# An FFN with fp32 weights on eight cores: w1 brought in by single blocks of 128 hidden units into four buffers, and its narrow last block taken in one pass of weights

**Profiler page.** How to read it: one execution, slowest core, us unless ns; L and a number is a source line. 1 busy time by engine, 2 the same in 40 slices (tenths; PEclk the granted TensorE clock), 3 DMA queues, 4 the chain that set the end, 5 groups by cost and what they waited for, 6 DMA issues and landing times.

```text
span 2086.9 us, 30643 instructions; the slowest of 8 cores (2064.8 to 2086.9 us)
## 1 busy us (share of the span) xinstructions
PE 1781.4 (85%) x10744; PEld 847.0 (41%) x10944; DVE 932.2 (45%) x1689; ACT 857.7 (41%) x1477; POOL 843.6 (40%) x892
## 2 busy tenths in 40 slices
PE   3799999846578778999999999767778899999998
PEld 1355555422234334444444444334434344444443
DVE  1377777625557773222211212657774222223324
ACT  1478888725457663222111101556664121112211
POOL 2667777718967661110000014977771120001100
PEclk9899999968889888999999999988989999999999
DMA  9734454693786876684025441686775774017713
GB/s 174 187 73 92 90 88 89 95 108 82 83 114 99 89 99 102 107 125 59 11 36 71 69 81 30 78 100 108 104 93 104 115 116 69 27 25 152 144 61 101
DMA packets 359155, 190.44 MB, mean 91 GB/s; under 512 B 284204, under 2 KB 333868, under 8 KB 359008
## 3 DMA queue, kind: packets, MB, share of 16 engines
q1 hardware_dynamic: 294656, 99.91, 30.9%
q0 software_dynamic: 64352, 88.56, 25.9%
HBM read 167.40 MB, written 16.78 MB: 88 GB/s over the span
## 4 chain that ended last, share of the span: by engine, by line
PE 62%; DMA 20%; POOL 5%; DVE 4%; ACT 3%; issue 3%; SPq 3%; POOLq 0%; ACTq 0%; DVEq 0%
PE pX L1022 9%; PE pJ L814 9%; PE pJ L1022 6%; DMA h2B<-x_sb 5%; DMA i_pt<-i_p 5%; DMA w1bf<-w1p 4%; DMA o_pt<-o_p 4%; PE pJ L1003 4%; PE pJ L1002 3%; PE pX L1003 3%; PE pS L1003 3%; PE tbf L1003 3%; PE tr L1002 3%; PE pS L1002 3%; PE pX L1002 3%
## 5 line engine op out<-in xcount | busy, mean ns | idle before, releaser
L562 POOL DMA_DIRECT2D w1bf<-w1p x72 | 55.5, 772 | 587.9 <-PE tbf L1003 564.7
L930 PE MATMUL pJ<-i_wqkv,i_xT 128*128 128x512 bf16 x738 | 191.1, 404 | 30.5 <-DVE i_xT L1378 12.1
L1022 PE MATMUL pX<-w2bf,geglu 128*128 128x512 bf16 (+1 forms) x859 | 197.6, 380 | 1.4 <-issue 0.2
L1467 DVE SCALAR_TENSOR_TENSOR geglu<-pX,b1a_sb,gelu 128x512 bf16<-128x512 f32 x88 | 62.0, 746 | 266.1 <-PE pX L1003 266.1
L1210 ACT ACTIVATE gelu<-pJ,b1g_sb 128x512 f32<-128x512 f32 x88 | 55.7, 684 | 291.0 <-PE pJ L1003 291.0
L1210 ACT ACTIVATE gelu<-pS,b1g_sb 128x512 f32<-128x512 f32 (+1 forms) x88 | 55.7, 683 | 241.1 <-PE pS L1003 241.1
L1002 PE MATMUL pJ<-ln2T,w1bf 128*128 128x512 bf16 x336 | 132.3, 394 | 19.0 <-DMA w1bf<-w1p 17.0
L1003 PE MATMUL pJ<-ln2T,w1bf 128*128 128x512 bf16 x352 | 138.5, 393 | 3.6 <-DVE x_sb L1400 2.9
L1003 PE MATMUL pX<-ln2T,w1bf 128*128 128x512 bf16 x352 | 133.4, 379 | 0.7
L1003 PE MATMUL tbf<-ln2T,w1bf 128*128 128x512 bf16 (+1 forms) x352 | 133.4, 379 | 0.6
L1003 PE MATMUL pS<-ln2T,w1bf 128*128 128x512 bf16 (+1 forms) x352 | 133.4, 379 | 0.6
(11 more groups left out here) (176 smaller groups left out, 3840.4 us busy)
## 6 DMA issues: line engine op xcount, KB each, us to landing
w1bf<-w1p POOLq DMA_DIRECT2D x36, 1024.0 KB, 10.4
w2bf<-w POOLq DMA_DIRECT2D x42, 256.0 KB, 11.5
x_scratch<-x_sb POOLq DMA_DIRECT2D x16, 512.0 KB, 4.0
x1b<-x_scratch SPq DMA_DIRECT2D x16, 512.0 KB, 4.8
h2B<-x_sb SPq DMA_DIRECT2D x32, 254.0 KB
out<-x_sb SPq DMA_DIRECT2D x15, 512.0 KB, 2.9
i_wqkv<-wqkv POOLq DMA_DIRECT2D x16, 384.0 KB, 14.2
x_sb<-x POOLq DMA_DIRECT2D x1, 4096.0 KB, 84.1
```

The costliest lines, as they stand in the source:

```text
L562: pool.dma_start(bass.AP(FB[l].w1[n % 2], j * 512, [[4096, 128], [512, nj], [1, gw]]), bass.AP(dram[f"w1p{l}"].tensor, j * 2 * HID * 128 + ...
L930: last = pe.matmul(ps[:], B.xT[e % 2][:, x:x + 128], B.wqkv[:, o:o + INNER], start=(j == 0), stop=(j == 7))
L1022: last = pe.matmul(ps[:, 0:512], B.gg[0:kw, (ii * NHT + kk) * 128:(ii * NHT + kk) * 128 + 128], B.w2[0:kw, kk * D + n * 512:kk * D + n * 5 ...
L1467: dve.scalar_tensor_tensor(out, HB[ht % 2][2 + half][0:ow, :].rearrange("p (t k) -> p t k", t=4), b1a[l][0:ow, ht:ht + 1], B.gl[half][0:ow ...
```

**Timings so far.**

| | before |
|---|---|
| time, median of 3 runs | 2087.56 us (2083.96 to 2088.21) |
| span of the profiled execution, slowest core (core 6) | 2086.9 us |
| spans of the 8 cores in it | 2064.8 to 2086.9 us |
| TensorE busy with matmuls | 1781.4 us (85%) |
| VectorE, ScalarE, GpSimd busy | 932.2, 857.7, 843.6 us |
| mean granted TensorE clock, core 6 | 0.940 |
| chain that ended last: TensorE / DMA | 62% / 20% |
| in that chain, DMA of w1 | 4% |
| w1 loads on the page | x36 of 1024 KB, 10.4 us to landing |

**Task.**

```python
HID = 2730            # int(1024 * 4 * 2 / 3)
h = layernorm(shift_token(x)) * lg + lb      # [2048, 1024]
h = h @ w1 + b1                              # w1 [1024, 2 * HID]
a, g = split(h, 2, axis=-1)
x = x + (a * gelu(g)) @ w2 + b2              # w2 [HID, 1024]
```

**Change tried.** Four buffers of one block each take the place of two of two blocks, in the same space. A load waits for the block four before it. In HBM each block now lies whole, 8 KB in a row for each partition (before, a row of the load was 2 KB). In the last block the 42 value units and the 42 gate units lie in one block of weights, values from column 0 and gates from column 64; a single run of 8 weight blocks gives both in one PSUM bank per half, and ScalarE and VectorE read the gate from partitions 64 and up and the value from partition 0. For that block gelu waits for the same signal as the value.

```diff
+PACK = 64 + HID_LAST
...
-        din(f"w1p{l}", (D, 2 * HID))
+        din(f"w1p{l}", (NHT, 128, 2048))
...
-            w1=[ar(f"w1bf{l}_{i}", (128, 4096), BF16, w1 + i * 8192) for i in range(2)],
+            w1=[ar(f"w1bf{l}_{i}", (128, 2048), BF16, w1 + i * 4096) for i in range(4)],
...
-    w1_off = []
-    pos = 0
-    for m in range(NHT):
-        aw = min(128, HID - m * 128)
-        w1_off.append((pos, aw))
-        w1_off.append((pos + aw, aw))
-        pos += 2 * aw
-    NG = (2 * NHT + 3) // 4
-
-
-    w1_loads, total = [], [0, 0]
-    for n in range(4 * NG):
-        total[n % 2] += 8 if n % (2 * NG) < 2 else 1
-        w1_loads.append(total[n % 2])
-
-    def lanes(grp):
-        return [w1_off[grp * 4 + k][1] for k in range(4) if grp * 4 + k < 2 * NHT]
+    def width(ht):
+        return 128 if ht < NHT - 1 else HID_LAST
+
+    def w1_stride(ht):
+
+        return 256 if ht < NHT - 1 else 128
+
+
+    w1_loads, total = [], [0, 0, 0, 0]
+    for n in range(4 * NHT):
+        total[n % 4] += 4 if n % (2 * NHT) < 4 else 1
+        w1_loads.append(total[n % 4])
...
-        def load_w1(l, tc, grp, j=0, nj=8):
-            n = (l * 2 + tc) * NG + grp
-            if n >= 2:
-                pool.wait_ge(fP_a, (n - 2) // NG * NHT + 2 * ((n - 2) % NG) + 2)
-            gw = sum(lanes(grp))
-            pool.dma_start(
-                bass.AP(FB[l].w1[n % 2], j * 512, [[4096, 128], [512, nj], [1, gw]]),
-                bass.AP(dram[f"w1p{l}"].tensor, j * 2 * HID * 128 + w1_off[grp * 4][0],
-                        [[2 * HID, 128], [2 * HID * 128, nj], [1, gw]])).then_inc(D_w1[n % 2], 16)
+        def load_w1(l, tc, ht, a=0, z=4):
+
+            n, k = (l * 2 + tc) * NHT + ht, 2 * w1_stride(ht)
+            if n >= 4:
+                pool.wait_ge(fP_a, n - 3)
+            pool.dma_start(FB[l].w1[n % 4][:, a * k:z * k], dram[f"w1p{l}"][ht][:, a * k:z * k]).then_inc(D_w1[n % 4], 16)
...
-                load_w1(l, 0, k // 8, k % 8, 1)
+                load_w1(l, 0, k // 4, k % 4, k % 4 + 1)
...
-            for grp in range(2, NG):
-                load_w1(l, 0, grp)
-                if grp < 10:
-                    load_w2(l, 2 + 2 * grp, 4 + 2 * grp)
-                if grp in (3, 7):
-                    ln_root(l, 8 + (grp - 3) // 2)
-                    ln_root(l, 9 + (grp - 3) // 2)
+            for ht in range(4, NHT):
+                load_w1(l, 0, ht)
+                if ht < 20:
+                    load_w2(l, ht + 2, ht + 3)
+                if ht in (7, 15):
+                    ln_root(l, 8 + (ht - 7) // 4)
+                    ln_root(l, 9 + (ht - 7) // 4)
             load_w1(l, 1, 0)
+            load_w1(l, 1, 1)
             ln_root(l, 12)
             ln_root(l, 13)
-            load_w1(l, 1, 1)
+            load_w1(l, 1, 2)
+            load_w1(l, 1, 3)
             ln_root(l, 14)
             ln_root(l, 15)
-            for grp in range(2, NG):
-                load_w1(l, 1, grp)
-                if l and grp < 10:
-                    last_root(grp - 2)
+            for ht in range(4, NHT):
+                load_w1(l, 1, ht)
+                if l and ht % 2 == 0 and ht < 20:
+                    last_root(ht // 2 - 2)
...
-                n, m, ow = c * NG + ht // 2, c * NHT + ht, w1_off[2 * ht][1]
-                off = sum(lanes(ht // 2)[:2 * (ht % 2)])
+                m, kw = c * NHT + ht, w1_stride(ht)
                 gate0, gate1, val0, val1 = HB[ht % 2]
-                if ht % 2 == 0:
-                    pe.wait_ge(D_w1[n % 2], 16 * w1_loads[n])
+                pe.wait_ge(D_w1[m % 4], 16 * w1_loads[m])
                 if ht == 0 and tc == 0:
                     pe.wait_ge(*it_done["h", l, 1, 3])
                 if ht == 0 and tc:
@@ -996,11 +989,22 @@
                     pe.wait_ge(fV_x, 16 * c)
                 if m >= 2:
                     pe.wait_ge(fV_gg, 2 * (m - 1))
-                for o, b0, b1, done in ((off + ow, gate0, gate1, fP_g), (off, val0, val1, fP_a)):
+                if ht == NHT - 1:
+
                     for j in range(8):
-                        blk = B.w1[n % 2][:, j * 512 + o:j * 512 + o + ow]
-                        pe.matmul(b0[0:ow, :], blk, B.ln2T[:, j * 1024:j * 1024 + 512], start=(j == 0), stop=(j == 7))
-                        last = pe.matmul(b1[0:ow, :], blk, B.ln2T[:, j * 1024 + 512:j * 1024 + 1024],
+                        blk = B.w1[m % 4][:, j * kw:j * kw + PACK]
+                        first = pe.matmul(gate0[0:PACK, :], blk, B.ln2T[:, j * 1024:j * 1024 + 512],
+                                          start=(j == 0), stop=(j == 7))
+                        last = pe.matmul(gate1[0:PACK, :], blk, B.ln2T[:, j * 1024 + 512:j * 1024 + 1024],
+                                         start=(j == 0), stop=(j == 7))
+                    first.then_inc(fP_g, 1)
+                    last.then_inc(fP_a, 1)
+                    continue
+                for o, b0, b1, done in ((128, gate0, gate1, fP_g), (0, val0, val1, fP_a)):
+                    for j in range(8):
+                        blk = B.w1[m % 4][:, j * kw + o:j * kw + o + 128]
+                        pe.matmul(b0, blk, B.ln2T[:, j * 1024:j * 1024 + 512], start=(j == 0), stop=(j == 7))
+                        last = pe.matmul(b1, blk, B.ln2T[:, j * 1024 + 512:j * 1024 + 1024],
                                          start=(j == 0), stop=(j == 7))
                     last.then_inc(done, 1)
...
+                ow, m, g0 = width(ht), c * NHT + ht, 64 * (ht == NHT - 1)
+                act.wait_ge(fP_a if g0 else fP_g, m + 1)
                 for half in range(2):
                     if m:
                         act.wait_ge(fV_gg, 2 * m - 1 + half)
-                    act.activation(FB[l].gl[half][0:ow, :], HB[ht % 2][half][0:ow, :], AF.Gelu,
-                                   bias=b1g[l][0:ow, ht:ht + 1]).then_inc(fA_g, 1)
+                    act.activation(FB[l].gl[half][0:ow, :], HB[ht % 2][half][g0:g0 + ow, :], AF.Gelu,
+                                   bias=b1g[l][g0:g0 + ow, ht:ht + 1]).then_inc(fA_g, 1)
...
+                ow, m, v = width(ht), c * NHT + ht, 2 * (ht < NHT - 1)
                 dve.wait_ge(fP_a, m + 1)
                 for half in range(2):
                     dve.wait_ge(fA_g, 2 * m + half + 1)
                     out = B.gg[0:ow, half * 4 * NHT * 128:(half + 1) * 4 * NHT * 128].rearrange(
                         "p (t k) -> p t k", t=4)[:, :, ht * 128:ht * 128 + 128]
-                    dve.scalar_tensor_tensor(out, HB[ht % 2][2 + half][0:ow, :].rearrange("p (t k) -> p t k", t=4),
+                    dve.scalar_tensor_tensor(out, HB[ht % 2][v + half][0:ow, :].rearrange("p (t k) -> p t k", t=4),
...
+        w1p = np.zeros((NHT, 128, 2048), f)
         b1av = np.zeros((128, NHT), f)
         b1gv = np.zeros((128, NHT), f)
-        pos = 0
         for m in range(NHT):
-            aw = min(128, HID - m * 128)
-            b1av[0:aw, m] = b1p[pos:pos + aw]
-            b1gv[0:aw, m] = b1p[pos + aw:pos + 2 * aw]
-            pos += 2 * aw
+            a, aw = m * 128, min(128, HID - m * 128)
+            n, g, gp = (256, 128, 0) if aw == 128 else (128, 64, 64)
+            blk = np.zeros((128, 8, n), f)
+            blk[:, :, 0:aw] = w1[:, a:a + aw].reshape(8, 128, aw).transpose(1, 0, 2)
+            blk[:, :, g:g + aw] = w1[:, HID + a:HID + a + aw].reshape(8, 128, aw).transpose(1, 0, 2)
+            w1p[m, :, 0:8 * n] = blk.reshape(128, 8 * n)
+            b1av[0:aw, m] = b1[a:a + aw]
+            b1gv[gp:gp + aw, m] = b1[HID + a:HID + a + aw]
```

More of the change, by code:

```diff
@@ L242, in build @@
     D_x1 = [sem("D_x1_0"), sem("D_x1_1")]
-    D_wqkv, D_woi, D_w2, D_w1 = sem("D_wqkv"), sem("D_woi"), sem("D_w2"), [sem("D_w1_0"), sem("D_w1_1")]
+    D_wqkv, D_woi, D_w2, D_w1 = sem("D_wqkv"), sem("D_woi"), sem("D_w2"), [sem(f"D_w1_{i}") for i in range(4)]
     D_rot = [sem("D_rot_0"), sem("D_rot_1")]
@@ L1204, in ffn @@
             for ht in range(NHT):
-                ow, m = w1_off[2 * ht][1], c * NHT + ht
-                act.wait_ge(fP_g, m + 1)
+                ow, m, g0 = width(ht), c * NHT + ht, 64 * (ht == NHT - 1)
+                act.wait_ge(fP_a if g0 else fP_g, m + 1)
                 for half in range(2):
@@ L1564, in _prep_host @@
         b1 = inputs["L0_ffn_b1"][l]
-        perm = []
-        for m in range(NHT):
-            aw = min(128, HID - m * 128)
[L1568 to L1572, removed]
+        w1p = np.zeros((NHT, 128, 2048), f)
         b1av = np.zeros((128, NHT), f)
         b1gv = np.zeros((128, NHT), f)
-        pos = 0
         for m in range(NHT):
-            aw = min(128, HID - m * 128)
-            b1av[0:aw, m] = b1p[pos:pos + aw]
-            b1gv[0:aw, m] = b1p[pos + aw:pos + 2 * aw]
-            pos += 2 * aw
+            a, aw = m * 128, min(128, HID - m * 128)
[6 more added lines that the diff above has]
+            b1gv[gp:gp + aw, m] = b1[HID + a:HID + a + aw]
         qs = inputs["L0_ffn_q_scale"][l]
```

**After the run.** Faster: a run takes 0.83% less time than it did.

| | before | after |
|---|---|---|
| time, median of 8 runs | 2085.1 us | 2067.6 us |
| ratio | | 0.9917, 95% interval 0.9898 to 0.9936 |
| span of the profiled execution | 2086.9 us | 2067.3 us (that execution took 2068.88 us) |
| spans of its 8 cores | 2064.8 to 2086.9 us | 2048.4 to 2067.3 us |

The kernel is 17.5 us faster, where about 36 us were forecast. Two of the eight runs after (2264 and 2283 us) had one die at a lower clock, and the ratio leaves them out.

What follows compares the result with a forecast made beforehand. It took TensorE to set the pace in the FFN passes, held up by late w1. Narrow block 14 us plus waits up to 27 us made 41 us, taken as 36 us: 2052 us, range 2040 to 2074.

Steps and rivals of the forecast that it cites:

- The narrow block: Last block of each of four FFN passes: 16 of 32 matmuls go, 3.5 us each pass, 14 us, all on the chain.
- the later gelu: Last block: gelu and product start later, but the w2 stage has 21 other blocks, 4.6 us of matmuls, ahead of it.
- The waits of TensorE for w1: FFN passes: five waits for late w1, 7.9 us in layer 0 and 9.0 us in layer 1, gone or nearly so.
- 10 us of lower clock behind them: After each w1 wait, matmuls follow by 0.43 us for some 4 us: estimated 2 us more each, 10 us in all.
- The other side of the forecast: First passes: single loads landing no sooner than pairs pace 36 blocks, 126 us more, about 2173 us; slower given 0.04.
- waits gone, so 27 us gained: FFN passes: loads now have three blocks, about 20.7 us, at half the size, so waits vanish: up to 27 us.
- The reason given for the late w1: Layer 0's first pass: w2 loads share the queue; a late load took 16.9 us against 13.8 us from two blocks.
- The allowance of 5 us: Whole kernel: 41 us taken as 36 us, since the slowest core counts and others may have lost less at waits.

**Why the prediction had the direction right and the gain twice too large.**

The main cause of the measured 17.5 us (2085.1 to 2067.6 us): the change removed 16 matmuls from each of four passes and all of TensorE's waits for w1, about 40 us, but its whole rows in HBM made the w1 packets four times as large, which delayed another DMA on one of the same engines, and 15.5 us of the 40 came back as a new wait and the lower clock behind it. 2.4 us more came back at the program's end, and 5 us in the attention, unexplained. With everything else of the change kept and packets of 1 KB, the first passes took 148.9 and 150.1 us instead of 154.8 and 159.7 us, and the kernel about 2050 us.

Point by point, by medians over the cores:

1. The narrow block was forecast at 3.5 us in each of four passes, 14 us, all on the chain. Right: alone it took 4.1, 3.6, 3.2 and 3.6 us from the passes, 14.5 us. The shorter last block also hides the later gelu, as was said, behind the 21 blocks of w2.

2. The waits of TensorE for w1, 17 us and 10 us of lower clock behind them, were forecast to go. They went: no core waited for w1 any more, and against the narrow block alone, single loads in four buffers with 1 KB packets took 12.9 and 12.5 us from the two first passes, 25.4 us against the forecast of 27. The other side of the forecast, loads that land no sooner than the 10.4 us of a pair and so set the pace, did not come: a single load landed in 6.5 us (median).

3. The step that failed is the sum, "waits gone, so 27 us gained": it gave the larger rows no price, and they cost 15.5 us in the first passes. The DMA that copies the shifted features for the layernorm, 127 rows of 2 KB, runs on one DMA engine and takes turns there with w1, packet for packet. Before, a w1 packet took 96 ns in its turn; in the new layout one takes 324 ns. On the slowest core, in layer 1, a copy was under way for 45 us, VectorE waited 17.9 us for it, and TensorE, which may be two blocks ahead of VectorE, waited 8.7 us; behind that its matmuls followed each other by 0.43 us instead of 0.22 for 5 us (granted clock 0.66 on average over 8 us). This is shown by the layout alone put back (1 KB packets: longest such wait of TensorE 1.9 us on any core), and from the other side by spreading the copy over the engines with the large packets kept (first passes 148.5 and 149.4 us).

4. The reason given for the late w1, that loads of w2 share its queue and two blocks leave only 13.8 us, was wrong in its first half. With the copy of the shifted features spread and nothing else changed, pairs in two buffers came in time (within 12.5 us, before within 18.2 us), and the first passes took 152.8 and 154.1 us, near the 152.1 us of a second pass. So the loads of w2 on the queue are not enough to make w1 late; whether the copy alone, without them, would be, no run shows. What made a load of w1 last 16.9 us was its share on the one engine, where each packet of it waited for one of the copy. Which of the two came late changed with the packet size: with w1 packets of 1 KB in pairs it was w1, with packets of 4 KB the other DMA; with single blocks of 1 KB packets neither held TensorE for more than 1.9 us.

5. The 2.4 us at the end were not thought of. GpSimd's part of the program closes with a DRAIN; it took 7.2 us instead of 1.4 us on every core, and the program ended 0.2 us behind it (before, 3.6 us behind it). The lines of its queue, before and after:

```profile
L1529 POOLq DRAIN x1: 1402/1402/1402, 2081.9 to 2081.9; - x1
```

```profile
L1533 POOLq DRAIN x1: 7196/7196/7196, 2059.9 to 2059.9; - x1
```

With 1 KB packets and the same 206 DMAs issued by GpSimd it took 2.4 us, and with the 166 DMAs of pairs, also with the narrow block, 1.4 us. So the narrow block has no part in it, the single loads account for 1 us, and the other 4.8 us came with the layout; what in the layout does it was not settled.

6. The allowance of 5 us, because other cores may have lost less at the waits, had no ground: all cores had about the same waits for w1 before (17.0 to 19.7 us in sum). That the attention took 5.0 us more in the new kernel (2.2 and 2.8 us in two stages; with the narrow block alone 2.5 and 2.3 us) equals it by luck. This loss stays unexplained and is not clear of the spread between the cores.

The sum by stages: -14.5 us (narrow block), -25.4 us (single loads, four buffers), +15.5 us (large packets, first passes), +2.4 us (end), +5.0 us (attention): -17.0 us, against 17.5 us measured.

The page "DMA: Bandwidth & Descriptors" of the Trainium skill (section "Queues, rings and completion order") says that each engine goes round the queues that have work and takes a whole packet, typically some 9 to 17 descriptors, from one before it switches. The trace of the kernel before agrees with the going round, but shows a single row as the turn: rows of 1 KB and of 2 KB of the two queues start one for one, 170 ns from one row of a queue to its next.

**What to carry to other kernels.**

Before a load is made "better" by longer rows, look at which other DMAs are in flight with it, and on how many engines they run: here two queues took turns on a shared engine, packet by packet, and w1 packets four times as large made the other DMA late. A copy of 127 rows is worth cutting into 112 and 15: here that alone took 4.5% off the old kernel, and the cut and the change together took 5.4% off. When a wait goes away, ask what the next one in line is; here VectorE had already waited for the same copy before the change, and TensorE had hardly felt it (1.2 us at most on any core). The page before had the hint: in the chain that ended last this copy held 5% of the span, and the loads of w1 4%.

**What the runs showed of the hardware.**

The copy of 127 rows, 254 KB, took 10.2 to 11.5 us on one engine where little came between (127 packets of 84 ns, 80 ns from start to start), and 38 to 52 us for a pair of them within a first pass, beside loads of w1 and w2. Cut into 112 and 15 rows, its packets started within 0.7 to 3.5 us, mostly 1.2 to 1.8 us.

The DMA issued behind such a copy on SyncE's queue held that queue: for about 4 us in the inner attention, and in the FFN passes for up to 20.8 us in the kernel before and 29.3 us after. The transposes of attention weights that follow on the queue were late with it (9.6 us to landing in the kernel before, 3.4 us with the copy cut; medians of the first behind each copy), and this cost more in the attention (77 us by medians of the cores) than in the passes that the change is about.
